# Loading three of four batches one attention unit later, and their fourth's product one step group later, in a two-layer kernel

## The diff under test

The loads of batches 0 to 2 leave unit 14, where they stood ahead of that unit's `max_rows`, for unit 15, between the stores of unit 14's second half and those of unit 15's first half. On TensorE, the product for batch 3 leaves group 8 of unit 15 (behind the weighted sums of group 7) for group 9 (behind those of group 8). The waits inside both functions stay as they are.

```diff
@@ -1626,9 +1626,9 @@
                 more = not (isinstance(u, int) and u >= NU - 2)
                 if not first:
                     weighted(u - 1, 1)
+                if last:
+                    first_in(slice(0, B - 1), s_in0, NU - 1)
                 weighted(u, 0)
-                if isinstance(u, int) and u == NU - 2:
-                    first_in(slice(0, B - 1), s_in0, NU - 1)
                 if last:
                     first_in(slice(B - 1, B), s_in1, NU)
                 if more:
@@ -1803,7 +1803,7 @@
                         times_v(*((u, p, g - 1) if g else (u - 1, 1 - p, NG - 1)))
                     if last and g == 4:
                         first_product(range(B - 1))
-                    if last and g == NG - 2:
+                    if last and g == NG - 1:
                         first_product(range(B - 1, B))
                     while items:
                         next_item()
```

## What the kernel has to compute

```python
# x: (4, 1024, 128), 16 heads of 8
def _L0_attn_ref(x, w_qkv, w_out):
    qkv = x @ w_qkv
    q, k, v = jnp.split(qkv, 3, axis=-1)
    ...
    scores = jnp.einsum('bhqd,bhkd->bhqk', q, k) * scale
    scores = jnp.where(causal[None, None, :, :], scores, -jnp.inf)
    weights = jax.nn.softmax(scores, axis=-1)
    out = jnp.einsum('bhqk,bhkd->bhqd', weights, v)
    out = out.transpose(0, 2, 1, 3).reshape(B, T, C)
    return out @ w_out

x = _layernorm(x + _L0_attn_ref(x, L0_attn_w_qkv, L0_attn_w_out), axis=-1)
x = _layernorm(x + _L0_ffn_ref(x, ...), axis=-1)
x = _layernorm(x + _L1_attn_ref(x, ...), axis=-1)
x = _layernorm(x + _L1_ffn_ref(x, ...), axis=-1)
```

## Baseline

| | |
|---|---|
| time, median of 3 runs (lowest to highest) | 1327.74 us (1325.05 to 1329.17) |
| profiled execution: its time, span | 1327.74 us, 1326.0 us |
| busy over the span: TensorE, VectorE, ScalarE, GpSimd | 92%, 70%, 49%, 36% |
| mean granted TensorE clock | 0.984 |
| granted clock from 450 to 545 us | 1.00 |
| reciprocal and multiply of batches 0 to 2 (L1976, L1978) | 2.53 and 0.94 us |
| last weighted sums of the attention end (L1750) | 526.53 us |

### Its profile

One profiled execution on the slowest core, in us unless ns is written; L12 is line 12 of the kernel. 1 busy time (PEld: TensorE's weight loads), 2 busy tenths in 40 slices (PEclk: granted clock), 3 DMA queues, 4 the chain that ended last, 5 costly groups with the idle time before them and its releaser, 6 DMA issues. The chain is left out here.

```text
span 1326.0 us, 44686 instructions
## 1 busy us (share of the span) xinstructions
PE 1224.1 (92%) x16747; PEld 753.5 (57%) x16747; DVE 931.5 (70%) x1960; ACT 646.5 (49%) x1330; POOL 475.6 (36%) x516
## 2 busy tenths in 40 slices
PE   6799999999999997999999999999999998999993
PEld 3344444444444443356656475665647565789993
DVE  6778888778888872267585866758586773867665
ACT  3356676666667667242332424233242422446665
POOL 7411111121111113024261534426153542557556
PEclk8899999999999999999999999999999998999997
DMA  6461112212111121330130403013040304323344
GB/s 199 134 225 50 48 49 54 60 50 62 50 48 50 53 59 36 120 93 3 41 85 16 109 10 105 10 42 83 16 115 0 90 9 130 97 56 91 84 141 133
DMA packets 84771, 96.33 MB, mean 73 GB/s; under 512 B 15840, under 2 KB 67040, under 8 KB 84496
## 3 DMA queue, kind: packets, MB, share of 16 engines
q1 hardware_dynamic: 79140, 82.17, 22.5%
q0 software_dynamic: 5472, 12.07, 3.0%
q10 hardware_dynamic: 12, 0.01, 0.0%
HBM read 51.33 MB, written 22.56 MB: 56 GB/s over the span
## 5 line engine op out<-in xcount | busy, mean ns | idle before, releaser
L1921 DVE TENSOR_REDUCE arena<-banks 128x4 f32<-128x512 f32 (+3 forms) x336 | 343.3, 1067 | 81.7 <-PE banks L1683 77.4
L1855 ACT ACTIVATE arena<-banks 128x512 f32<-128x512 f32 x576 | 304.8, 605 | 147.6 <-PE banks L1683 142.6
L1683 PE MATMUL banks<-arena 99*32 99x512 bf16 (+7 forms) x6144 | 335.0, 329 | 21.8 <-ACT arena L1855 11.6
L1683 PEld LDWEIGHTS banks<-arena 96*32 96x32 bf16 (+1 forms) x6144 | 150.8, 97 | 184.0 <-ACT arena L1855 67.3
L493 PE MATMUL banks<-arena,h 128*128 128x512 f32 x512 | 226.7, 593 | 2.4 <-DVEq L419 1.0
L2056 POOL TENSOR_SCALAR_AFFINE_SELECT arena<-arena 128x512 f32<-128x512 f32 x128 | 79.6, 634 | 367.9 <-ACT arena L1855 366.3
L1750 PE MATMUL banks<-arena 128*32 128x512 f32 (+3 forms) x1536 | 152.6, 487 | 8.6 <-POOL arena L2056 8.4
L493 PEld LDWEIGHTS banks<-arena,h 128*128 128x128 f32 x512 | 94.8, 190 | 109.9 <-issue 104.6
L658 ACT ACTIVATE arena<-banks,sh 128x512 f32<-128x512 f32 x64 | 44.0, 687 | 218.4 <-PE banks L493 218.4
L697 POOL TENSOR_TENSOR arena<-arena,qdec 128x512 f32<-128x512 f32 x64 | 87.7, 1394 | 67.1 <-DVE arena L601 46.5
L1683 PE MATMUL banks<-mask_qk,identb 128*32 128x128 bf16 x2048 | 102.9, 222 | 0.5 <-issue 0.5
(11 more groups left out here) (210 smaller groups left out, 1789.3 us busy)
## 6 DMA issues: line engine op xcount, KB each, us to landing
arena<-arena SPq DMA_DIRECT2D x160, 128.0 KB, 2.6
arena<-k_parts SPq DMA_DIRECT2D x96, 96.0 KB
arena<-rows SPq DMA_DIRECT2D x71, 65.0 KB, 1.9
arena<-q_parts SPq DMA_DIRECT2D x64, 64.0 KB
arena<-best SPq DMA_DIRECT2D x16, 256.0 KB, 3.8
k_parts<-arena SPq DMA_DIRECT2D x24, 128.0 KB, 3.6
q_parts<-arena POOLq DMA_DIRECT2D x24, 128.0 KB, 3.1
arena<-q_parts SPq DMA_DIRECT2D x32, 96.0 KB
```

Of the source, the lines that this page charges most:

```text
L1683: ins = nc.tensor.matmul(dst[c:c + 32, :], lhs[:, c:c + 32], rhs, start=start, stop=stop, skip_group_check=True)
L1855: nc.scalar.activation(pe_[:, s % NSLOT, :], score[s % NBANK], ACT.Exp, scale=SCALE0)\
L1921: nc.vector.tensor_reduce(mx[:, 1 if k0 else 0, qt, hs[0]:hs[-1] + 1], src, AX.X, ALU.max)\
```

## On the chip

The edit cost 0.70% of the run time.

| | before | after |
|---|---|---|
| median of 5 runs | 1327.42 us | 1337.13 us (1335.64 to 1339.59) |
| ratio of the times | | 1.0070, 95% interval 1.0053 to 1.0088 |
| profiled execution: its time, span | 1327.74, 1326.0 us | 1334.37, 1332.6 us |
| longest wait of TensorE, 505 to 545 us | 1.3 us | 3.0 and 2.4 us |

The account below looks back on a forecast made before the run. In the last of 16 attention units TensorE and ScalarE feed each other, so a TensorE wait lengthens the stage. Waits of 2.4 + 2.6 = 5.0 us take 1327.7 to about 1332.8 us, range 1329.8 to 1335.8.

Parts of the forecast that it names:

- both waits: Last attention unit: TensorE stands 2.4 us for the loads of batches 0 to 2 and 2.6 us around batch 3.
- the first wait: Before the product of batches 0 to 2: later loads make TensorE stand 1.9 to 2.8 us, taken as 2.4.
- a chain of five sizes: Issues of 0.4 and up to 1.57 us, third load's landing 1.8 to 2.7, reciprocal 2.53, multiply 0.94.
- the loads would find their count complete: Loads of batches 0 to 2, behind the stores: their semaphore count was complete long before, so they go at once.
- The second wait: Last weighted sums: batch 3's product moves from 522.70 to about 525.4, so they move to about 528.5, 2.6 us later.
- The reason given: GpSimd takes batch 3's power ahead of its last triangle, which the last weighted sums need; product to sums 3.2 us.
- the product taken out ahead of the last scores would win nothing: The 0.5 us taken out ahead of the last scores doesn't help, because the triangle before is bound by ScalarE.
- Nothing came back within the stage: Behind the first wait: nothing gives its 2.4 us back, since ScalarE runs out of scores meanwhile.

## Review

### Why the prediction was wrong

It forecast slower by 5.0 us, to 1332.8, and the kernel took 1337.1, slower by 9.7 and above the range. The direction and both waits were right. What was missing is a second cost nearly as large as the first. The forecast's own terms, 1327.7 and 5.0, give 1332.7; the 0.1 us changes nothing.

**The main cause.** Both moves make TensorE stand, for 3.05 and 2.37 us longer than before, and each time its granted clock falls from 1.00 to 0.50, so the matmuls that follow run at 1.2 GHz: +2.02 us behind the first wait, +2.92 us behind the second. Waits 5.42, clock 4.94, together 10.36 us in the stretch from the last sums ahead of the first product to the first hidden-layer product behind the gate (35.21 us against 24.85). With unread matmuls in the idle places the clock stayed at 1.00, the two slow stretches took 4.34 and 8.48 us (before: 4.37 and 8.48), and 4.96 us were left. The data were still late: the stretch with the first wait was 2.61 us longer than before instead of 3.05, because the last load landed in 4.0 us instead of 4.3. The timed loss fell from 9.7 us (interval 7.0 to 11.7) to 4.5 (2.0 to 7.0) with it. So the slow matmuls don't come from the transfers or the bunched work beside them, which were there all the same.

**The failed step: pricing the work behind a wait at its old durations.** The prediction added only the times that TensorE would stand, 2.4 and 2.6 us, and put the clock behind them at nothing without a reason. The kernel before had 1.00 there, but its longest wait in this place was 1.3 us; with the two new waits the clock cost 4.94 us. The Trainium skill, "TensorE: Matmul & The Clock Gate", section "HAM oscillation — how this bites in real kernels", describes waits for a transfer that make the gate throttle TensorE again, so that the next tile of work starts cold; this trace agrees, with the clock at 0.50 from 513.5 to 520.3 us and a wait of 2.97 us, from 512.2 to 515.2, that ends with late loads. By the section "What's actually happening" of that page the clock has two levels, 1.2 and 2.4 GHz; the windows here agree, with 0.50 and 1.00, and values in between only where a window spans a change.

**The first wait: forecast 1.9 to 2.8 us, taken as 2.4; measured 3.05 longer than before.** It was a chain of five sizes of which three were off and nearly cancelled, which was luck. The second load issued in 0.48 us, not 1.57, and the multiply took 0.56 us, not 0.94; but the last load landed 4.3 us after its issue, not 1.8 to 2.7. VectorE so began at 511.9 us, 0.2 us behind the 510.8 to 511.7 that were forecast for the landing, and the product at 515.18. Part of the late landing is only the quick issue seen from the other side: from the first load's issue to the last one's landing it took 5.3 us, and 4.8 in the kernel before. The stores just ahead are not shown as the cause, as the first two loads, nearer to them, landed in 2.9 and 3.0 us (before: 3.1 and 3.7). Why the third took longest stays open. That the loads would find their count complete was right: they issued directly behind the stores. With the loads moved alone this wait and its clock cost 5.0 us of the stretch, and the kernel took 1330.2 us beside 1326.7.

**The second wait: forecast 2.6 us, measured 2.37.** The product of batch 3 went from a place where it had cost no wait to one where its norm is not done in time. With this moved alone, wait and clock cost 5.1 us, and the kernel took 1332.8 us beside 1326.7. The reason given, that GpSimd takes the power ahead of its last triangle, was 1.0 us of it, by one execution: with that triangle put ahead of the power, the last weighted sums started right behind the product, but the transpose then waited 1.65 us for the norm. The rest is the path product, add, statistics, power, scale, transpose, which had been hidden under a group of scores and sums. That the product taken out ahead of the last scores would win nothing was right: the sums behind those scores waited 1.15 us for their triangle instead of 0.62.

**Nothing came back within the stage**, as forecast: with the loads moved alone, the stretch from the second group of weighted sums behind the product to the next stage took 11.00 us, and 11.01 before. Behind the first wait ScalarE also ran dry (idle 4.83 us ahead of its next exponential, by its timeline).

What is not settled: how much idle time, and in which arrangement, lets the clock fall. With only the two long waits filled, idle pieces of 1.15, 0.49 and 0.97 us close together still cost 1.7 us of clock in the next stage; in the kernel before 0.62, 0.47 and 0.98 us did not.

### What to carry to other kernels

Price a new wait of TensorE twice: the time that it stands, and the matmuls behind it at half the clock. Here two waits that were 3.05 and 2.37 us longer cost 2.0 and 2.9 us more in slow matmuls. In a stage where the clock is 1.00 and TensorE waits on others, early loads and early side products are worth keeping even if they look idle for 10 us, because they are what keeps the wait from opening. If a wait can't be removed, unread matmuls in an unused bank can buy the clock back; here the short gaps up to the next stage had to be filled as well. Look also at what a wait counts: here the reciprocal waited until 511.8 us for an input that neither it nor the multiply reads, while the two loads that they read had landed by 510.0. By these landings a wait for those two alone would open some 1.8 us earlier, an estimate that no run here tried.

### What the runs showed of the hardware

- The clock fell to 0.50 around waits of TensorE of 2.97 and 2.43 us in the kernel after, 2.76 us with the loads moved alone, 2.43 with the product moved alone and 2.56 with GpSimd's triangle put first; and once, with the long waits filled, after pieces of 1.15, 0.49 and 0.97 us. It need not fall while TensorE stands: in the kernel after it fell 1.3 us into the first wait and 0.9 us behind the end of the second, with the triangle first 1.3 us behind the end of the first.
- The price of a fall varies with how it lies to the work: about the same wait cost 2.02 us in the kernel after, 2.18 with the loads moved alone and 1.25 with the triangle first (from the product of batches 0 to 2 to the second group of weighted sums behind it).
- The same wait can cost more or less from one execution to the next: behind a wait of 4.33 us near 1120 us, which the change doesn't touch, the same work took 16.1 us in one profiled execution and 14.6 in the other, with the clock fallen in both.
- The third load, of 128x3x128 elements, landed 3.9 to 4.3 us after its issue in the five profiled executions where it stood behind the eight stores of unit 14's second half, and 2.7 and 3.3 us in the two where it stood in unit 14. The one for batch 3, of a third of the size, took 1.8 in the kernel before and after.
- VectorE's multiply of 128x384 took 0.94 us in the two executions where GpSimd zeroed a triangle beside it, and 0.56 in the five where GpSimd stood. The scale of 128x128 for batch 3 took 0.64 us beside GpSimd's last triangle and 0.35 with that triangle put first. No run was made to separate this from other causes.
